# Context statistics per batch inside the turns, loads in the order of the first batch, int8 conversion in pieces, one-instruction aggregation

**Profile.** The page is one execution under the profiler, slowest core; times in us unless marked ns, Lnnn a source line. Parts: engine busy times, 40 slices in busy tenths (PEclk is TensorE's granted clock), DMA queues, the critical chain, the costliest instruction groups (busy, mean ns, idle before and its releaser), DMA issues.

```text
span 661.7 us, 10430 instructions
## 1 busy us (share of the span) xinstructions
PE 488.0 (74%) x3886; PEld 336.2 (51%) x3886; DVE 392.5 (59%) x1184; ACT 249.7 (38%) x521; POOL 133.5 (20%) x148
## 2 busy tenths in 40 slices
PE   3118365898898878645756779998999888678885
PEld 3015233566566645434355456676666456356553
DVE  3361152686678555596894634655464543689983
ACT  3003021665465533234552243544554245122220
POOL 1022020345544540000002211121112000021220
PEclk9999575999999976776986778989998797679997
DMA  5333985554663380040001636536533500000000
GB/s 178 133 106 72 272 272 107 121 129 103 144 132 96 77 192 2 18 94 1 0 1 44 161 60 152 119 89 140 119 88 71 115 1 2 1 8 9 14 15 14
DMA packets 42823, 57.42 MB, mean 87 GB/s; under 512 B 19046, under 2 KB 35238, under 8 KB 40960
## 3 DMA queue, kind: packets, MB, share of 16 engines
q1 hardware_dynamic: 42772, 56.75, 35.5%
HBM read 43.60 MB, written 12.95 MB: 85 GB/s over the span
## 4 chain that ended last, share of the span: by engine, by line
PE 36%; DVE 26%; issue 24%; DMA 7%; ACT 4%; POOL 1%; SPq 1%; POOLq 0%; ACTq 0%; DVEq 0%
PE psum L1236 8%; DMA arena<-in_ctx_n 5%; DVE arena L903 4%; PE psum L1269 3%; PE psum L1451 3%; PE psum L1220 3%; PE psum L1253 3%; PE psum L1287 3%; PE psum L1333 2%; DVE arena L907 2%; PE psum L1468 2%; PE psum L1300 2%; DVE arena L894 2%; DMA arena<-k_scr 1%; DVE arena L889 1%
## 5 line engine op out<-in xcount | busy, mean ns | idle before, releaser
L1269 PE MATMUL psum<-arena 99*112 99x375 bf16 (+1 forms) x256 | 90.1, 368 | 41.2 <-issue 24.6
L659 ACT ACTIVATE arena<-psum 125x448 f32<-125x448 f32 x192 | 94.5, 542 | 64.2 <-PE psum L1287 62.5
L907 DVE CUSTOM_DVE_ANT_0 arena<-psum,maskqk 112x375 bf16<-112x375 f32 x128 | 68.4, 545 | 49.2 <-issue 48.5
L903 DVE TENSOR_REDUCE arena<-psum 112x1 f32<-112x375 f32 x128 | 65.9, 541 | 50.4 <-PE psum L1269 49.2
L490 POOL TENSOR_TENSOR arena<-arena 128x224 f32<-128x224 f32 (+1 forms) x32 | 33.8, 1058 | 264.9 <-ACT arena L644 264.9
L1287 PEld LDWEIGHTS psum<-arena 102*125 102x125 bf16 x768 | 71.2, 148 | 17.1 <-ACT arena L659 5.5
L1287 PE MATMUL psum<-arena 102*125 102x112 bf16 x768 | 74.3, 232 | 3.3 <-ACT arena L659 3.3
L1269 PEld LDWEIGHTS psum<-arena 99*112 99x112 bf16 (+1 forms) x256 | 34.3, 138 | 71.8 <-issue 53.0
L877 DVE SCALAR_TENSOR_TENSOR arena<-psum,b_k,arena 128x375 f32<-128x375 f32 x32 | 19.5, 609 | 71.1 <-PE psum L1236 71.1
L1236 PE MATMUL psum<-arena,w_k 128*128 128x375 f32 x128 | 58.8, 591 | 1.8 <-DVE arena L877 1.8
L1300 PE MATMUL psum<-arena 125*32 125x112 f32 x1536 | 59.0, 274 | 0.0
(11 more groups left out here) (206 smaller groups left out, 737.9 us busy)
## 6 DMA issues: line engine op xcount, KB each, us to landing
k_scr<-arena SPq DMA_DIRECT2D x48, 187.5 KB, 2.8
arena<-k_scr SPq DMA_DIRECT2D x16, 562.5 KB, 6.2
arena<-k_scr SPq DMA_DIRECT2D x16, 375.0 KB, 7.7
arena<-in_ctx_n SPq DMA_DIRECT2D x2, 1500.0 KB
arena<-in_ctx_n SPq DMA_DIRECT2D x8, 375.0 KB
arena<-k_scr SPq DMA_DIRECT2D x16, 187.5 KB, 8.8
arena<-in_ctx_T SPq DMA_DIRECT2D x8, 375.0 KB, 3.4
q_scr<-arena SPq DMA_DIRECT2D x48, 56.0 KB, 2.2
```

Source lines behind the costliest of these rows:

```text
L659: act.activation(pr[k % NP], t_bank[k % 2][0:KP, 0:GROUP * SQ], ACT.Exp).then_inc(s["p_ready"], 1)
L903: dve.tensor_reduce(nmax[:, k:k + 1], s_bank[at_bank][0:SQ, 0:SK], AX.X, ALU.max, negate=True).then_inc(s["nmax_ready"], 1)
L907: dve.tensor_tensor_reduce(masked[at_bank], s_bank[at_bank][0:SQ, 0:SK], maskqk[:, :], 1.0, -2 * INF, ALU.add, ALU.max, accum_out=nmax[:, ...
L1269: pe.matmul(s_bank[at % NS][0:SQ, 0:SK], qx[i][0:rows, k, :], kx[i][0:rows, k, :], start=True, stop=True).then_inc(s["s_mm"], 1)
```

**Starting point.**

- time, median of 3 runs: 662.85 us (662.29 to 662.94)
- profiled execution, its own time: 663.47 us
- its span: 661.7 us, mean granted clock 0.871
- TensorE matmul busy: 488.0 us (74%)
- VectorE busy: 392.5 us (59%)
- ScalarE busy: 249.7 us (38%)
- GpSimd busy: 133.5 us (20%)
- prologue, 0 to 92 us: TensorE 36.88, VectorE 35.78, ScalarE 17.54 us busy, DMA share 0.56
- layer 0 turns to the context of layer 1, 92 to 360 us: TensorE 196.87, VectorE 178.54, ScalarE 121.22 us busy, DMA share 0.37

**Computes.**

```python
# layer 0: cross attention with layer norm of tokens and context, 16 heads of 16
xn, kvn = layer_norm(x), layer_norm(ctx)
q, (k, v) = xn @ w_q, split(kvn @ w_kv)
attn = softmax(where(mask == 0, -1e9, q @ k.T * 0.25))
x = x + tanh(g_xattn[0]) * ((attn @ v) @ w_proj + b_proj)
# layer 0 feed-forward, int8: one scale for all activations, one per row of a weight
z = fake_quant(layernorm(x))                       # global maximum of |z|
h = fake_quant(silu(z @ wq_gate.T) * (z @ wq_up.T))  # global maximum of |h|
x = x + tanh(g_ffn[0]) * (h @ wq_down.T)
# layer 1: cross attention on layernorm(x) and the raw context, then a blockwise fp4 feed-forward
x = x + tanh(g_xattn[1]) * mha(layernorm(x), ctx)
x = x + tanh(g_ffn[1]) * fp4_ffn(layernorm(x))
```

**Patch.** The load of the whole context into `ctx_all` is gone. Batches 0 to 2 of the context go straight to their buffers, batch 0 ahead of most loads; w_raw comes in two halves on ScalarE's queue. Statistics of a context batch are taken by VectorE at the end of a turn (C, for the batch three turns on), their square root by ScalarE at the start of the next turn (R), and `bn_aggr` takes the place of the eight small operations of `moments`. Key work of batch 0 comes ahead of its query work. The int8 weights are loaded before the keys of batch 0 are placed and converted in twelve pieces, eight in the prologue, two in the last turn, two in the drain; their transposes are spread over the drain, and VectorE copies them out of PSUM. The fp4 pieces move one turn on. In the second feed-forward the tile beyond the last is no longer quantised.

```diff
 ORDER = (
-    ("qh S0 S1 K1 ... S4 V2 N0 T0 T1 S5 N1 T2 ... PV3 N2 T6 ... PV7 N3 S12 ... W2 QX A G Q K0 OUT"),
+    ("qh R S0 S1 K1 ... S4 V2 N0 T0 T1 S5 T2 ... PV3 N1 T6 ... PV7 N2 S12 ... S14 N3 ... W2 QX A G Q K0 OUT C"),
-LAST_TURN = "S15 I0 D A G OUT NK0 NK1"
-DRAIN = ("T0 T1 TV NV0 T2 T3 PV0 PV1 nkh NV1 T4 T5 I1 PV2 PV3 NV2 T6 T7 PV4 PV5 nkm T8 T9 I2 PV6 ... E SD D G OUT WT")
+FIRST = "X0 X1 K0 K1 QX kh Q qh R1 V0 km V1 qm V2"
+SECOND = "XR X0 X1 QX Q K0"
+LAST_TURN = "S15 W1 D W2 A G OUT NK0 NK1 I8 I9"
+DRAIN = (
+    "T0 T1 NV0 T2 T3 I10 PV0 PV1 nkh NV1 T4 T5 I11 PV2 PV3 NV2 WT0 T6 T7 PV4 PV5 nkm WT1 T8 T9 WT2 PV6 PV7 TV WT3 ... WT4 PV10 PV11 E WT5 TS D G OUT",
...
+I_EARLY = 8
...
-    iteration(b, True, True, True, True)
+    iteration(b, True, True, True, b + 2 < NB)
...
 # sync: order of the transfers
-sp.dma_start(x[:, 0:NB, :], a["x"])
-graw, vecs, w_raw; masks; ctx_all in two halves; ob_row, w_o[0]; ...
+graw, vecs; craw[0]; x[:, 0:2, :]; masks; one_scr; x[:, 2:NB, :]; craw[1], craw[2]
...
+s = attn[0]; mask rows stored; load_keep(0, 0..2); constant_rows(0, 0..1); ob_row, w_o[0]
+for n in range(3):
+    sp.dma_start(wT1[n][:, :], a[f"ffn0_{n}"]).then_inc(ffn_w_loaded[0], 16)
+sp.wait_ge(const_rows[0], 64)
+place_fill(s, 0)
+store_keys(s, 0)
+store_queries(s, 0)
+place_keys(s, 0)
+place_queries(s, 0)
...
 # scalar
+for lo in (0, 2 * D):
+    act.dma_start(w_raw[:, :, lo:lo + 2 * D], a["w_attn0"][:, :, lo:lo + 2 * D]).then_inc(w_raw_loaded, 16)
+def context_deviations(n):
+    act.wait_ge(var_ready, context_norm(n))
+    act.activation(c_std[:, :], c_mv[:, :, 1], ACT.Sqrt, bias=eps_col[0:KP, :]).then_inc(std_ready, 1)
...
 # vector
+def context_moments(n):
+    dve.wait_ge(craw_loaded[n % NBUF], (n // NBUF + 1) * 16)
+    for c in range(KC):
+        last = dve.bn_stats(c_stat[:, c, :], craw[n % NBUF][0:KP, c * D:(c + 1) * D])
+    chain(last)
+    for c in range(KC):
+        last = dve.bn_aggr(c_mv[:, c, :], c_stat[:, c, :])
+    last.then_inc(var_ready, 1)
...
+    context_moments(0)
+    mask_rows()
+    for k in range(1, 1 + KC):
+        normalise(0, k)
+    first_token_norms(NORM["x01"], 0, 2)
+    normalise(0, 0)
+    biases()
+    keys(0, 0, 0)
+    keys(0, 1, 0)
+    context_moments(1)
+    for k in (1, 2, 3, 0):
+        normalise(1, k)
+    dve.wait_ge(tokens_and_projection_loaded, 64)
+    first_token_norms(NORM["x_rest"], 2, NB)
+    context_moments(2)
+    gate_factors()
+    projection_bias()
+    dve.wait_ge(w0_scaled, 2 * 3)
+    dve.tensor_copy(gm[0:1, 13:14], graw[0:1, 0:1]).then_inc(prologue_done, 1)
+    quantise_int8(0)
+    quantise_int8(1)
+    keys(0, 0, 1)
+    for piece in range(2, I_EARLY):
+        quantise_int8(piece)
```

More of the change, by code:

```diff
@@ L97, in turn_items @@
 def turn_items(l, turn):
[L99 to L102, removed]
+    if turn == NB:
+        names = DRAIN[l]
     elif l == 0 and turn == NB - 1:
-        head = ORDER[l].split()
-        names = " ".join(head[:head.index("S15")]) + " " + LAST_TURN
+        names = ORDER[l][:ORDER[l].index("S15")] + LAST_TURN
     else:
@@ L109, in turn_items @@
         kind, k, n = item(name, turn)
-        if kind == "W" and not 1 <= turn < NB - 1:
+        if kind == "W" and not 2 <= turn < NB:
             continue
-        if kind in ("T", "PV", "E", "D", "G", "OUT", "S", "A", "K", "V", "kh", "km", "qh", "qm", "N", "X", "QX", "Q") and not 0 <= n < NB:
-            continue
-        if l and kind in ("I", "NK", "NV", "nkh", "nkm", "WT"):
+        if kind in ("T", "PV", "E", "D", "G", "OUT", "S", "A", "K", "V", "kh", "km", "qh", "qm", "N", "C", "R", "X", "QX", "Q") and not 0 <= n < NB:
             continue
@@ L155, in build_program @@
         gates = sb("gates", [128, 6])
-        ln_m = sb("ln_m", [SQ, NB + 1])
-        ln_r = sb("ln_r", [SQ, NB + 1])
+        ln_r = sb("ln_r", [SQ, NB])
         x_stat = sb("x_stat", [SQ, NB, 6])
-        ctx_m = sb("ctx_m", [KP, (NB + 1) * KC])
-        ctx_r = sb("ctx_r", [KP, (NB + 1) * KC])
-        lt = [sb(f"ln_tmp{i}", [128, NB * KC]) for i in range(4)]
+        x_mv = sb("x_mv", [SQ, NB, 2])
+        x_tmp = sb("x_tmp", [SQ, NB])
+        c_stat = sb("c_stat", [KP, KC, 6])
+        c_mv = sb("c_mv", [KP, KC, 2])
+        c_std = sb("c_std", [KP, KC])
+        c_r = sb("c_r", [KP, KC])
+        x_std = sb("x_std", [SQ, NB])
+        eps_col = sb("eps_col", [128, 1])
         w_q = [sb(f"w_q{l}", [128, HALF, D]) for l in range(2)]
@@ L300, in build_program @@
         prologue_done, const_rows = sem("prologue_done"), [sem(f"const_rows{l}") for l in range(2)]
-        attn = []
+        heads, attn = {n: sem(n) for n in ("pvT_mm", "oT_mm", "oT_ready", "out_mm")}, []
         for l in range(2):
@@ L323, in _ @@
         def _(sp):
-            sp.dma_start(x[:, 0:NB, :], a["x"]).then_inc(x_loaded, 16)
-            for t, n in ((graw[:, :], "scal"), (vecs, "vecs"), (w_raw, "w_attn0")):
+            for t, n in ((graw[:, :], "scal"), (vecs, "vecs")):
                 sp.dma_start(t, a[n]).then_inc(small_loaded, 16)
+            sp.dma_start(craw[0][0:KP, :], a["ctx_n"][0]).then_inc(craw_loaded[0], 16)
+            sp.dma_start(x[:, 0:2, :], a["x"][:, 0:2, :]).then_inc(x_loaded, 16)
             for t, n in ((m_int, "mask0"), (m_bytes, "mask1"), (mqk_bytes, "maskqk")):
                 sp.dma_start(t, a[n]).then_inc(masks_loaded, 16)
[L329 to L335, removed]
             sp.wait_ge(one_row, 2)
@@ L423, in _ @@
             s = attn[0]
+            sp.wait_ge(mask_rows_ready, 1)
+            sp.dma_start(keep_scr.rearrange("l b n -> b l n"), m_rows[:, 0:2, :]).then_inc(mask_rows_stored, 16)
+            sp.dma_start(fill_scr, m_rows[:, 2:5, :]).then_inc(mask_rows_stored, 16)
+            sp.wait_ge(mask_rows_stored, 32)
             for n in range(NBUF):
-                load_context(0, n)
+                load_keep(0, n)
             sp.wait_ge(one_stored, 32)
+            for i in range(2):
+                constant_rows(0, i)
+            for l in range(2):
+                sp.dma_start(ob_row[:, l, :], a[f"w_o{l}"][HD:HD + 1, 0, :]).then_inc(tokens_and_projection_loaded, 16)
+            sp.dma_start(w_o[0][:, :, :], a["w_attn0"][:, :, 3 * D:4 * D]).then_inc(tokens_and_projection_loaded, 16)
+            for n in range(3):
[6 more added lines that the diff above has]
+            place_queries(s, 0)
             sp.wait_ge(prologue_done, 1)
@@ L498, in _ @@
                 s = attn[l]
+                if l:
+                    pool.wait_ge(g0["y_done"], NB)
+                for i in range(l, NBUF - (l == 0)):
+                    pool.memset(vx[i][:, :, :, HD:], 1.0)
+                pool.memset(nparts, 0.0).then_inc(ones_beside_v[l], 1)
                 if l == 0:
                     pool.memset(w4_tiny[:, :], 0.0).then_inc(w4_ready, 1)
[L502 to L509, removed]
                 def prepare(n):
@@ L544, in _ @@
                         prepare(turn + 1)
-                    if l == 0 and 1 <= turn < NB - 1:
-                        quantise_weights(turn)
+                    if l == 0 and 2 <= turn < NB:
+                        quantise_weights(turn - 1)
                 if l == 0:
@@ L581, in _, with token_deviations @@
         def _(act):
-            act.wait_ge(small_loaded, 48)
+            for lo in (0, 2 * D):
+                act.dma_start(w_raw[:, :, lo:lo + 2 * D], a["w_attn0"][:, :, lo:lo + 2 * D]).then_inc(w_raw_loaded, 16)
+            def token_deviations(number, first, end, var=None):
+                act.wait_ge(var_ready, number)
+                act.activation(x_std[:, first:end], x_mv[:, first:end, 1] if var is None else var, ACT.Sqrt, bias=eps_col[0:SQ, :]
+                               ).then_inc(std_ready, 1)
@@ new lines, in context_deviations, with first_deviations, scale_weights @@
+            def context_deviations(n):
+                act.wait_ge(var_ready, context_norm(n))
+                act.activation(c_std[:, :], c_mv[:, :, 1], ACT.Sqrt, bias=eps_col[0:KP, :]).then_inc(std_ready, 1)
+            def first_deviations(number, first, end):
+                token_deviations(number, first, end)
+                token_deviations(number + 1, first, end, x_tmp[:, first:end])
+            def scale_weights(w, v, lo):
+                for kk in range(HALF):
+                    act.activation(w[0][:, kk, :], w_raw[:, kk, lo:lo + D], ACT.Copy, scale=vecs[:, v, kk:kk + 1]
+                                   ).then_inc(w0_scaled, 1)
@@ L592, in _ @@
[L592 to L610, removed]
+            context_deviations(0)
@@ L612, in prep_step, with copy_weights @@
+            act.wait_ge(w_raw_loaded, 32)
+            scale_weights(w_k, 2, D)
+            def copy_weights():
+                for n, (m, lo, cols, bank, _) in enumerate(weight_units(1)):
+                    act.wait_ge(wT_mm[1], n + 1)
+                    act.activation(wT1[m][:, lo:lo + cols], banks[bank][:, 0:cols], ACT.Copy).then_inc(wT_ready[1], 1)
             def prep_step(l, kind, k, n):
```

(171 more changed lines are left out.)

259 lines of the change are left out of this document (108 added, 151 removed), and 7 rows, old and new, of tables (DRAIN, ORDER).

**After the run.** The edit saved 3.5% of the run time.

| | before | after |
|---|---|---|
| time, median | 662.89 us (662.29 to 665.13) | 641.32 us (638.45 to 649.19) |
| ratio of the times | | 0.9654, 95% interval 0.9589 to 0.9719 |
| second measurement of the same kernel | 662.31 us | 640.24 us, ratio 0.9644 (0.9573 to 0.9715) |

The change made the kernel about 3.5% faster, some 22 us, in both measurements. The span of 639.2 us is 22.5 us shorter than the span before.

A forecast was written before the change was run, and what follows sets the result against it. The prediction took the prologue to be bound by loads. Its terms summed as 662.85 - 25 - 5 - 13 - 4 + 10 = 626 us, 8 times in 10 between 608 and 645 us.

The forecast's parts named there:

- 25 us gained: Prologue: keys of batch 0 about 30 us earlier, so first score maximum near 52 us instead of 76.96, 25 us gained.
- 5 us: Turn 0: int8 weights load earlier, so the 10.53 us of issue beside bulk weight loads shrinks, 5 us gained.
- 13 us gained: End of layer 0: most int8 conversion and 4.21 us of ScalarE copies leave the path, 13 us gained.
- About 1.7 us a turn, 10 us in all: Six turns get VectorE statistics and a square root among exponentials; about 1.7 us a turn shows, 10 us lost.
- 4 us: Last stage and before layer 1: the dropped tile and the shorter statistics give 4 us.

**Why the forecast had the direction right and the gain too large.**

The forecast was 626 us with a range of 608 to 645; measured were 641.3 and 640.2 us. Two terms of its sum were mis-sized by about 8 us each, in the same direction; two others came out larger than forecast by 2 us together.

**The main cause of the gain: batch 0 of the context is loaded first.** With batch 0 put behind some 3.8 MB of other loads, the rest of the change kept, the kernel was only 0.6% below the kernel before; with batch 0 first it is 3.5% below. The first score maximum moved from 76.96 to 60.18 us.

**"25 us gained" ahead of the first maximum: 16.8 us measured, the first step that failed.** The forecast had the keys of batch 0 about 30 us earlier, their way through DRAM unchanged, and some 5 us lost to the int8 conversion ahead of the first maximum. The last key matmul was read out of PSUM at 29.21 us in place of 56.95, 27.7 us earlier. But from the end of that read-out to the first score matmul passed 24.5 us (29.82 to 54.34) where it had been 18.8 (57.56 to 76.39). So this way became 5.7 us longer. Most of that lies before the last split of the keys ends on GpSimd, 10.3 us after the read-out (at 40.10 us) in place of 6.0: the second part of the keys was ready for ScalarE at 33.28 us and was copied at 37.70, since query work, a square root, the scaling of another weight and a copy of values, for which ScalarE waited 2.22 us, stand ahead of it in ScalarE's order. The cause of the rest stays open. The conversion cost what was foreseen: VectorE was converting int8 weights until 60.18 us, and with the conversion out of the prologue the first maximum came at 54.76.

**"5 us" in turn 0: 6.9 us measured, between the first score maximum of turn 0 and that of turn 1.** The stretch of waiting in the chain went from 10.53 to 4.82 us, after the int8 weights had been fetched earlier. That this is its cause was argued, not tested.

**"13 us gained" in the last turn and drain: 13.0 us measured, by the mechanism that was named.** The forecast had most of the int8 conversion leave the path there. With the conversion put back into the last turn and the drain, the drain took 43.40 us, against 31.85 in the changed kernel and 44.85 before. The early conversion so cost 5.4 us at the front and gave 11.6 us at the end: with it put back the whole took 646.73 us against 640.24.

**"About 1.7 us a turn, 10 us in all" for the statistics in the turns: 18.5 us measured, the second step that failed.** It took the price to be VectorE's sums and part of a wait for a square root, in six turns. VectorE's sums stand in five turns, and take 1.4 us in each. Without the sums and without the roots the kernel took 624.70 us, without the roots alone 621.76: the sums are free. The square roots alone cost 18.5 us (640.24 with them); without them the stretch in question took 155.26 us, against 173.21 with them and 154.74 before the change.

Each of the four roots in turns 2 to 5 makes ScalarE load a table, and load the exponentials' table again at their first use, 1.28 us, at a place where TensorE has nothing else to do and stands for 1.71 us, where it stood for 0.29 before. Over these turns the loss is 16.2 us (104.7 us with the roots, 88.5 without), of which four gaps of 1.4 us would make 5.6; so most of it comes with the granted TensorE clock, which without the roots is 1.00 (2.4 GHz) in all four turns and with them falls to 0.50 (1.2 GHz) for stretches of each of the first three and the start of the fourth. A turn with a mean clock of 0.98 took 23.55 us, which is 1.4 above the 22.13 of a turn without roots; one with 0.69 took 30.90 us. The forecast spoke of the root's own wait, and not of what TensorE does after it.

How the clock is tied to the gap is shown in part only. In turns 2 and 3 it falls within about 1 us of the end of the gap. In turns 4 and 5 it holds behind the same gap, and in turns 2 and 4 it falls at the end of the turn, where TensorE stands for 0.86 us, as it does at full clock in the kernel without the roots. Some 3 us of the 18.5 lie in turn 1, where the exponentials' table is loaded with and without the roots of later turns; why that turn differs stays open.

The Trainium skill says in "ScalarE: Activation LUTs", section "What ACT_TABLE_LOAD costs", that the load takes about 1283 ns for every set; the trace agrees, with 1.28 us for each. It adds some 1380 ns for a drain and so about 2.66 us a switch; the trace does not agree there: in turn 3 the copy ahead of the load ends at 145.82 us, the load begins at 145.84 and the exponentials at 147.13, 1.31 us for the whole switch.

**"4 us" for the dropped tile of the last feed-forward and the shorter statistics: 4.3 us came in the rest of the kernel, but not from the dropped tile.** The iteration that lost it takes as long as before, since VectorE waits longer in it. The rows are the first step of that iteration and of the next, before, and then after; both lie 9.04 us apart.

```profile
633.92 0.89 DVE L1091 TENSOR_TENSOR arena<-psum,arena 112x704 f32<-112x704 f32 x1 [1.01 <-PE psum L1451]
...
642.96 0.89 DVE L1091 TENSOR_TENSOR arena<-psum,arena 112x704 f32<-112x704 f32 x1 [0.25 <-PE psum L1451]
```

```profile
611.51 0.89 DVE L1157 TENSOR_TENSOR arena<-psum,arena 112x704 f32<-112x704 f32 x1 [1.01 <-PE psum L1540]
...
620.55 0.89 DVE L1157 TENSOR_TENSOR arena<-psum,arena 112x704 f32<-112x704 f32 x1 [1.26 <-PE psum L1540]
```

Of the 4.3 us, 1.9 lie between the scaling of all tokens and the first masked score of layer 1 (55.74 us before, 53.87 after); nearly all of the other 2.4 us lie between that score and the first of the steps shown (271.28 us before, 268.95 after), and where they come from is open.

**What to carry to other kernels.**

Fetch what the first item needs ahead of everything, and move work of one engine from a stage that waits long for it to one that waits less: the first gave some 17 to 20 us here, the second 6.5 (11.6 us in the drain, less 5.4 at the front). Before putting a function into a loop of exponentials, ask whether it needs another table, and where the reload falls: if TensorE has to stand for it, the price can be more than the gap, since the clock may fall. What is added to VectorE at a place where it idles can be free; the count of added microseconds says little until the engine that waits is named.

**What the runs showed of the hardware that was not expected.**

In turns that had run at full clock for 88.7 us on end before the change, a stand of 1.71 us of TensorE was followed by the lower clock within about 1 us in two turns of four, for 3 us in one and over 12 us in the other; in the other two turns the clock held. It also fell at the end of two turns, with no such stand just before. The mean granted clock of the four turns with a root and a reload was 0.90, 0.69, 0.98 and 0.95; with the roots gone, the same turns ran at 1.00 throughout. So the roots cost the clock here, but not each gap does, and what decides it stays open. Whether the reload matters in any way but by the gap it makes was not tried.

A switch of ScalarE from a copy to exponentials with another table took 1.31 us in all, of which the load is 1.28.
